# A decoder of twelve layers: keys of the first and last cross attention split in pieces, the middle one with folded key and value weights

## The chip, the cores and the metric

The kernel runs on one core of a Trainium2 chip. The metric is device time in microseconds (us), the median over runs of the whole program. In the profile, PE is TensorE (matmuls), PEld its weight loads, DVE is VectorE, ACT is ScalarE, POOL is GpSimd, and SP is the engine that issues the DMAs (SPq is its queue).

## What is computed

Eight sequences (`NB = 8`) of 100 tokens (`S`) with 128 channels pass through four blocks of self attention (or a state-space layer), cross attention to a context of 1444 rows of 128 channels (`CTX`), and a feed-forward layer. Each sublayer ends in a residual sum and a layer norm. The change touches the three cross attentions named x0, x1 and x3:

```
x0, x3 (16 heads of 8 channels; x0 masked, with biases):
    q, k, v = x Wq, ctx Wk, ctx Wv ;  y = softmax(q k^T) v Wo
x1 (one head of 128 channels):
    y = softmax((x Wq)(ctx Wk)^T / sqrt(128)) (ctx Wv)
```

## The kernel before

Everything is float32 with channels on the partitions: `X` is 128 x 800, sequence after sequence. There is no scheduler. Each engine has its own program, layer after layer (`LAYERS`), and the order on an engine is the order in which its function is written; engines wait for each other through counted semaphores (`of`, `at`).

**x0 and x3** (`cross_*`) run 8 bodies, one for each sequence b. In body b TensorE makes, head by head, `rows_of_queries` of sequence b+1 (L721: scores with queries on rows, from which DVE takes maxima, L1011), `rows_of_keys` of b (L734: scores with keys on rows, exponentiated by ACT, L922) and `product` (L747). Queries and keys are each three bfloat16 parts, laid under one another as rows of one operand. The keys of b+2 are made in body b: `keys` on TensorE in three chunks of 512, 512 and 420 columns (L692, at heads 2, 3, 4), `key_piece` on ACT into `kf` (L886), then the parts. The first part is ACT's (L879 in x3, a piece at a time; L892 in x0, whole), the rest is POOL's `split` (L833, L835, L837, each over all 1444 columns, in x0 after a product with the mask `m01`, L830). `keys_in` on SP (L595) writes the three parts to DRAM and waits until they are there; `operand` (L604, L606) reads them back as rows of `kk` and `qq` in 12 DMAs; behind it in the same queue `maxima` (L618) brings the maxima of b+1 into the operand. The last thing TensorE does in body b is `rows_of_keys(b, 1, 0)`, the first head of b+1, which waits for those maxima (semaphore `mx0`). In x0, SP then issues `context(b, 3)` and `mask(b, 3)`; POOL turns the mask into `m01` and a row of the operand (L819, L822) at the end of its body b.

**x1** (`x1_*`) is a loop over the 8 sequences: key projection (L1630), value projection (L1633), scores (L1641), sums over values (L1649), and the denominators as 12 matmuls with a tile of ones (L1651). DVE copies the values (L1680) and divides (L1683, L1685); ACT copies the keys and exponentiates (L1667). Every buffer is single.

## Time and profile before

| | us |
|---|---|
| median of 3 runs (lowest to highest) | 3055.35 (3051.28 to 3058.22) |
| profiled execution, its own time | 3072.08 |
| its span in the trace | 3070.0 |
| PE busy / DVE busy / ACT busy / POOL busy | 2399.1 / 1884.3 / 1237.2 / 956.7 |
| x0: X ready to X ready | 138.0 to 611.2 |
| x1: X ready to X ready | 880.2 to 1014.5 |
| x3: X ready to X ready | 2523.6 to 2959.2 |

The profile is of one execution, 16.7 us over the median. Its times are measured from the start of the span. "X ready" is where the layer norm's last product (L229) stands. PE is the busiest engine, but busy time is an average over layers with different limits, so the layers are read apart.

### The profile page before, as it was taken

The numbers are of one execution on the slowest core, as the hardware profiler recorded it, in microseconds if no ns is written. First come the engines' busy times: TensorE is split into PE (matmuls) and PEld (weight loads), VectorE is DVE, ScalarE is ACT, GpSimd is POOL, SyncE is SP. The second block draws the span as 40 slices with busy tenths as digits, with TensorE's granted clock in tenths as the row PEclk, the third lists the DMA queues.
The fourth block names the chain that finished last, engine by engine and source line by source line (L and its number), as shares of the span: only waits on it lengthen the run. The fifth ranks groups of instructions, "written<-read, shape, count | busy, mean of one in ns | idle before, by whom it ended". The sixth has DMA issues, their size and how long they took to land. (4 is left out here: it accounts for less than half of the span.)

```text
span 3070.0 us, 45779 instructions
## 1 busy us (share of the span) xinstructions
PE 2399.1 (78%) x18012; PEld 1534.9 (50%) x18012; DVE 1884.3 (61%) x3229; ACT 1237.2 (40%) x2079; POOL 956.7 (31%) x720
## 2 busy tenths in 40 slices
PE   5569898875679567799989999999873336999978
PEld 4436565632248454355545555555542223666743
DVE  5666566347822462576766667667618866666628
ACT  2215454633222234453435454454231111665655
POOL 3024443002400212166545564465531001221103
PEclk8658788975589777899999999999986665998989
DMA  1174645020001001000000000000000007556320
GB/s 71 32 142 87 119 91 95 7 123 0 0 29 62 0 1 30 13 17 24 7 17 7 17 20 11 8 8 7 7 38 1 0 14 129 94 102 97 50 85 25
DMA packets 53114, 129.78 MB, mean 42 GB/s; under 512 B 23684, under 2 KB 23684, under 8 KB 51644
## 3 DMA queue, kind: packets, MB, share of 16 engines
q1 hardware_dynamic: 52924, 127.16, 19.1%
q8 instruction: 130, 2.13, 0.3%
q14 instruction: 60, 0.49, 0.1%
HBM read 105.45 MB, written 20.69 MB: 41 GB/s over the span
## 5 line engine op out<-in xcount | busy, mean ns | idle before, releaser
L2550 POOL TENSOR_TENSOR arena<-arena,weights 120x800 f32<-120x800 f32 (+2 forms) x202 | 397.7, 2010 | 338.7 <-ACT weights L2178 338.7
L922 ACT ACTIVATE weights<-ps 120x400 f32<-120x400 f32 (+1 forms) x768 | 337.2, 502 | 324.2 <-PE ps L734 320.4
L1996 PE MATMUL ps<-arena 128*120 128x400 f32 (+2 forms) x832 | 323.9, 513 | 41.2 <-DVE arena L2364 31.9
L2008 PE MATMUL ps<-arena 120*128 120x400 f32 (+2 forms) x832 | 317.3, 506 | 8.7 <-ACT arena L2188 8.7
L2364 DVE SCALAR_TENSOR_TENSOR arena<-ps,arena 120x800 f32<-120x800 f32 (+2 forms) x208 | 217.1, 1046 | 142.2 <-issue 115.9
L1011 DVE TENSOR_REDUCE squares<-ps 100x1 f32<-100x512 f32 (+1 forms) x384 | 229.0, 652 | 118.7 <-PE ps L721 118.3
L734 PE MATMUL ps<-arena 101*120 101x100 bf16 (+1 forms) x3072 | 241.6, 231 | 65.6 <-DMA arena<-arena 59.8
L734 PEld LDWEIGHTS ps<-arena 101*120 101x120 bf16 (+1 forms) x3072 | 233.2, 148 | 117.6 <-DMA arena<-arena 59.2
L1011 DVE TENSOR_REDUCE residual<-ps 100x1 f32<-100x512 f32 (+1 forms) x384 | 226.6, 650 | 96.3 <-PE ps L721 96.0
L721 PE MATMUL ps<-arena 98*100 98x512 bf16 (+3 forms) x768 | 248.3, 434 | 11.3 <-DVE residual L1011 4.2
L1996 PEld LDWEIGHTS ps<-arena 128*120 128x120 f32 (+2 forms) x832 | 149.8, 185 | 181.9 <-issue 92.9
L2335 DVE TENSOR_REDUCE arena<-arena 120x16 f32<-120x1024 f32 (+2 forms) x104 | 126.0, 1217 | 179.6 <-ACT arena L2165 179.6
L2008 PEld LDWEIGHTS ps<-arena 120*128 120x128 f32 (+2 forms) x832 | 159.8, 193 | 137.0 <-issue 32.4
L2377 DVE TENSOR_TENSOR weights<-weights,arena 120x800 f32<-120x800 f32 (+2 forms) x176 | 209.6, 1191 | 1.7
L1976 PE MATMUL ps<-weights,arena 128*120 128x512 f32 (+2 forms) x416 | 197.2, 611 | 4.5 <-DVE weights L2346 3.3
L747 PE MATMUL ps<-weights,arena 121*9 121x100 f32 (+1 forms) x6144 | 192.3, 261 | 1.6 <-issue 1.0
L2188 ACT ACTIVATE arena<-arena 120x800 f32<-120x800 f32 (+2 forms) x208 | 169.9, 859 | 27.8 <-POOL arena L2550 27.8
L2165 ACT ACTIVATE arena<-ps 120x1024 f32<-120x1024 f32 (+2 forms) x104 | 106.5, 1024 | 110.2 <-PE ps L1976 110.2
L747 PEld LDWEIGHTS ps<-weights,arena 121*9 121x9 f32 (+1 forms) x6144 | 127.3, 93 | 46.7 <-issue 24.3
L721 PEld LDWEIGHTS ps<-arena 98*100 98x100 bf16 (+1 forms) x768 | 86.2, 136 | 111.6 <-issue 50.5
L1424 PE MATMUL ps<-arena,weights 40*128 40x400 f32 x128 | 90.8, 890 | 55.2 <-DVE arena L1574 54.5
L321 PE MATMUL ps<-weights,arena 128*100 128x128 f32 x48 | 17.3, 462 | 146.2 <-DVEq L517 126.6
(377 smaller groups left out, 3932.4 us busy)
## 6 DMA issues: line engine op xcount, KB each, us to landing
arena<-k_parts SPq DMA_DIRECT2D x192, 180.5 KB
arena<-ctx_in SPq DMA_DIRECT2D x24, 722.0 KB, 4.6
k_parts<-arena SPq DMA_DIRECT2D x16, 1083.0 KB, 4.6
arena<-stages_in SPq DMA_DIRECT2D x18, 512.0 KB, 3.8
arena<-mask_in SPq DMA_DIRECT2D x8, 722.0 KB, 8.4
weights<-ctx_in SPq DMA_DIRECT2D x8, 722.0 KB
weights<-packed_in SPq DMA_DIRECT2D x1, 4826.0 KB, 21.6
arena<-q_parts SPq DMA_DIRECT2D x192, 25.0 KB
```

Of the source, the lines that this page charges most:

```text
L721: pe.matmul(PSF[0:S, CHUNK * first + c0:CHUNK * first + c0 + m], CB["qq"][k][0:phase1, h // 2, (h % 2) * S:(h % 2 + 1) * S], CB["kk"][k][0 ...
L734: mm = pe.matmul(PS[0:m, 3 + g, (t % 4) * S:(t % 4 + 1) * S], CB["kk"][k][0:ROWS, h // 2, t0:t0 + m], CB["qq"][k][0:ROWS, h // 2, (h % 2) ...
L747: mm = pe.matmul(PS[SLOT * q:SLOT * q + VW, 7, g * S:(g + 1) * S], CB["v"][b.buf()][0:m, t, h, :], CB[f"pt_{L}"][0:m, h % RING, t, :], sta ...
L922: act.activation(pt[0:rows, 4 * g:4 * g + 4, :].rearrange("p t s -> p (t s)"), PS[0:rows, 3 + g, 0:4 * S], ACT.Exp).then_inc(of(L, "exp"), ...
L1011: dve.tensor_reduce(parts[:, h, j:j + 1], PSF[0:S, CHUNK * first + c0:CHUNK * first + c0 + m], AX, ALU.max) \
L1976: mm = pe.matmul(PS[0:XROWS[t], k + a, :], yt[b % 2][:, XCOL[t]:XCOL[t] + XROWS[t]], B2["wk"][t == LAT][:, 512 * a:512 * a + 512], start=T ...
L1996: mm = pe.matmul(PS[0:XROWS[t], k + a, c:c + UB2], yt[b % 2][:, XCOL[t]:XCOL[t] + XROWS[t]], B2["u"][:, int(t == LAT), a * UB2:(a + 1) * U ...
L2008: mm = pe.matmul(PS[:, a + 2 * (t == LAT), 0:UB2], y[b % 3][0:XROWS[t], t, :], s[0:XROWS[t], pos, a * UB2:(a + 1) * UB2], start=(pos == 0 ...
L2188: act.activation(s[0:m, pos, :], s[0:m, pos, :], ACT.Exp).then_inc(sem("x2_p"), 1)
L2364: dve.scalar_tensor_tensor(s[0:m, pos, :].rearrange("p (h s) -> p h s", h=UH), PSF[0:m, c:c + UW].rearrange("p (h s) -> p h s", h=UH), B2[ ...
L2377: dve.tensor_tensor(rm[0:m], s[0:m, first, :] if j == 0 else rm[0:m], s[0:m, pos, :], ALU.max).then_inc(sem("x2_max"), 1)
L2550: pool.tensor_tensor(a, a, B2["big"][0:XROWS[t]], ALU.subtract).then_inc(sem("x2_sub"), 1)
```

## The change

In x0 and x3 the work on a sequence's keys is cut at the three chunks: POOL's product with the mask and its three steps of the split are issued chunk by chunk, and ACT's first part in x0 too, at heads 4, 5 and 6 instead of once at head 7. The keys of the first two sequences are split as before. In x0, SP issues the DMA of the mask ahead of `keys_in` and not at the end of the body.

In x1 the key projection goes: the scores are (Wk q) times the raw context, where Wk is turned once by TensorE and u = Wk q is made once for all sequences. The context is turned by TensorE (`turn`), the softmax sums are taken over the turned context, and the value weights are applied once to the sum z of all sequences. The denominators are one matmul on a sum that DVE takes over the 12 tiles (`total`). The loop is written out, turned context, exponentials and sums have two buffers and the context has three, of which the first two are loaded before the layer begins. Scores of the next sequence stand ahead of the sums of this one. `f1_sync` waits for the end of x1 instead of its beginning.

```
-                        sync_wait(sp, *at(L, "split", splits(b.k + 2, masked) + 1))
+                        sync_wait(sp, *at(L, "split", split_step(b.k + 2, masked, "mask2")))
...
                 maxima(b, 0, 1)
+                if b.k + 3 < NB:
+                    mask(b, 3)
                 if b.k + 2 < NB:
                     keys_in(b, 2)
...
                     context(b, 3)
-                    mask(b, 3)
...
+            def split(b):
+                batch = b.k + 2
+                def masked_keys(j):
+                    c0, m = KEY_CHUNKS[j]
+                    pool.wait_ge(*at(L, "kf", b.piece(1 + j) + 1))
+                    pool.tensor_tensor(CB["kf"][:, c0:c0 + m], CB["kf"][:, c0:c0 + m], CB["m01"][:, c0:c0 + m], ALU.mult) \
+                        .then_inc(of(L, "split"), 1)
+                def parts(j):
+                    c0, m = KEY_CHUNKS[j]
+                    kf, kp = CB["kf"][:, c0:c0 + m], CB["kp"][:, :, c0:c0 + m]
+                    pool.wait_ge(*at(L, "split_act", 3 * batch + j + 1))
+                    pool.tensor_tensor(kf, kf, kp[:, 0, :], ALU.subtract).then_inc(of(L, "split"), 1)
+                    pool_wait(pool, *at(L, "split", split_step(batch, masked, f"rest{j}")))
+                    pool.tensor_copy(kp[:, 1, :], kf).then_inc(of(L, "split"), 1)
+                    pool.wait_ge(*at(L, "split", split_step(batch, masked, f"second{j}")))
+                    pool.tensor_tensor(kp[:, 2, :], kf, kp[:, 1, :], ALU.subtract).then_inc(of(L, "split"), 1)
+                if masked:
+                    masked_keys(0)
+                    masked_keys(1)
+                parts(0)
+                if masked:
+                    masked_keys(2)
+                parts(1)
+                parts(2)
...
+            def masked_first_part(b, j):
+                act.wait_ge(*at(L, "split", split_step(b.k + 2, masked, f"mask{j}")))
+                if j == 0:
+                    act.wait_ge(*at(L, "kw", b.n(16, 32)))
+                c0, m = KEY_CHUNKS[j]
+                act.activation(CB["kp"][:, 0, c0:c0 + m], CB["kf"][:, c0:c0 + m], ACT.Copy).then_inc(of(L, "split_act"), 1)
...
-                    if more and masked and h == 7:
-                        masked_first_part(b)
...
+                        if more and masked and 4 <= h <= 6:
+                            masked_first_part(b, h - 4)
...
+            for b in range(NB):
+                if b == 2:
+                    x_ready(sp, C_M, 1)
+                if b >= 3:
+                    sp.wait_ge(*at("x1", "scores", 3 * (b - 3) + 3))
+                sp.dma_start(XB["ctx"][b % 3], ctx_in[:, b * CTX:(b + 1) * CTX]).then_inc(of("x1", CTX_IN[b % 3]), 16)
...
+            def turn(b):
+                pe.wait_ge(*at("x1", CTX_IN[b % 3], 16 * (b // 3) + 16))
+                for t, (t0, n) in enumerate(KT_TILES):
+                    if t % 4 == 0 and b:
+                        pe.wait_ge(*at("x1", "vp", 3 * (b - 1) + t // 4 + 1))
+                    mm = pe.transpose(PS[0:n, 3 + t // 4, (t % 4) * 128:(t % 4) * 128 + 128], XB["ctx"][b % 3][:, t0:t0 + n], ident)
+                    if t % 4 == 3:
+                        mm.then_inc(of("x1", "v"), 1)
+            def scores(b):
+                for t, (t0, n) in enumerate(KT_TILES):
+                    if t % 4 == 0 and b:
+                        pe.wait_ge(*at("x1", "exp", 3 * (b - 1) + t // 4 + 1))
+                    mm = pe.matmul(PS[0:n, t // 4, (t % 4) * S:(t % 4 + 1) * S], XB["ctx"][b % 3][:, t0:t0 + n],
+                                   XB["u"][:, b * S:(b + 1) * S], start=True, stop=True)
+                    if t % 4 == 3:
+                        mm.then_inc(of("x1", "scores"), 1)
+            def sums(b):
+                if b:
+                    pe.wait_ge(*at("x1", "o", b))
+                for t, (t0, n) in enumerate(KT_TILES):
+                    if t % 4 == 0:
+                        pe.wait_ge(*at("x1", "vp", 3 * b + t // 4 + 1))
+                        pe.wait_ge(*at("x1", "exp", 3 * b + t // 4 + 1))
+                    mm = pe.matmul(PS[:, 6, 0:S], XB["ct"][b % 2][0:n, t, :], XB["pt"][b % 2][0:n, t, :],
+                                   start=(t == 0), stop=(t == NT - 1))
+                mm.then_inc(of("x1", "pv"), 1)
+            def denominator(b):
+                pe.wait_ge(*at("x1", "t", b + 1))
+                if b:
+                    pe.wait_ge(*at("x1", "rd", b))
+                pe.matmul(PS[:, 7, 0:S], XB["ones"][0:KROWS[0], :], XB["sums"][b % 2][0:KROWS[0], :], start=True, stop=True) \
+                    .then_inc(of("x1", "bc"), 1)
             loaded(pe, "x1_wq")
+            pe.transpose(PS[:, 2, 0:128], w("x1_wk"), ident).then_inc(of("x1", "k"), 1)
...
+            turn(0)
+            pe.wait_ge(*at("x1", "kf", 1))
+            for h in range(2):
+                pe.wait_ge(*at("x1", "qf", h + 1))
+                pe.matmul(bank(6 + h), XB["wkt"], half(XB["q"], h), start=True, stop=True).then_inc(of("x1", "k"), 1)
+            pe.wait_ge(*at("x1", "vzero", 3))
+            for h in range(2):
+                pe.wait_ge(*at("x1", "kf", 2 + h))
+            scores(0)
+            for b in range(NB):
+                if b + 1 < NB:
+                    turn(b + 1)
+                    scores(b + 1)
+                sums(b)
+                denominator(b)
+            pe.wait_ge(*at("x1", "exp", 3 * NB))
+            for h in range(2):
+                pe.wait_ge(*at("x1", "o", NB // 2 * (h + 1)))
+                pe.matmul(bank(h), w("x1_wv"), half(XB["z"], h), start=True, stop=True).then_inc(of("x1", "y"), 1)
...
+            def turned(b):
+                for j, rows in enumerate(KROWS):
+                    dve.wait_ge(*at("x1", "v", 3 * b + j + 1))
+                    if b >= 2:
+                        dve.wait_ge(*at("x1", "pv", b - 1))
+                    dve.tensor_copy(XB["ct"][b % 2][0:rows, 4 * j:4 * j + 4, :].rearrange("p t d -> p (t d)"),
+                                    PS[0:rows, 3 + j, 0:512]).then_inc(of("x1", "vp"), 1)
+            def total(b):
+                dve.wait_ge(*at("x1", "exp", 3 * b + 3))
+                if b >= 2:
+                    dve.wait_ge(*at("x1", "bc", b - 1))
+                dve.tensor_reduce(XB["sums"][b % 2][0:KROWS[0]], XB["pt"][b % 2][0:KROWS[0]].rearrange("p t s -> p s t"), AX, ALU.add) \
+                    .then_inc(of("x1", "t"), 1)
+            def normed(b):
+                dve.wait_ge(*at("x1", "bc", b + 1))
+                dve.reciprocal(XB["rd"], PS[:, 7, 0:S]).then_inc(of("x1", "rd"), 1)
+                dve.wait_ge(*at("x1", "rd", b + 1))
+                dve.wait_ge(*at("x1", "pv", b + 1))
+                dve.tensor_tensor(XB["z"][:, b * S:(b + 1) * S], PS[:, 6, 0:S], XB["rd"], ALU.mult).then_inc(of("x1", "o"), 1)
...
+            dve.wait_ge(*at("x1", "k", 1))
+            dve.tensor_copy(XB["wkt"], PS[:, 2, 0:128]).then_inc(of("x1", "kf"), 1)
+            turned(0)
+            for b in range(NB):
+                if b:
+                    normed(b - 1)
+                if b + 1 < NB:
+                    turned(b + 1)
+                total(b)
+            normed(NB - 1)
+            residual(dve, C_X1, lambda h: dve.wait_ge(*at("x1", "y", h + 1)), bank)
...
-            x_ready(sp, C_M, 1)
+            x_ready(sp, C_X1, 1)
```

The order on TensorE in the middle of x1 before, where one pass of the loop begins at L1630 (`ps` is PSUM, the first name the result):

```order
L1630 MATMUL ps<-arena,weights 128x512 x2
L1630 MATMUL ps<-arena,weights 128x420
L1633 MATMUL ps<-weights,arena 121x128 x4
L1633 MATMUL ps<-weights,arena 120x128 x8
L1637 REGISTER_ALU
L1639 REGISTER_ALU
L1641 ISA
L1641 MATMUL ps<-arena 121x100 x4
L1641 MATMUL ps<-arena 120x100 x8
L1646 REGISTER_ALU
L1647 REGISTER_ALU
L1649 MATMUL ps<-arena 128x100 x12
```

And the same place after (L1672 is `turn`, L1680 `scores`, both of the next sequence; L1692 `sums` and L1700 `denominator`, of this one):

```order
L1672 MATMUL ps<-weights,arena 121x128 x4
L1672 MATMUL ps<-weights,arena 120x128 x8
L1680 MATMUL ps<-arena 121x100 x4
L1680 MATMUL ps<-arena 120x100 x8
L1692 MATMUL ps<-arena 128x100 x12
L1700 MATMUL ps<-arena 128x100
```

Both projections and eleven of the twelve matmuls of the denominator have left the pass; no matmul now follows one whose result ACT or DVE must first turn into its operand.

The order on POOL in one body of x0 before, from the split to the maxima of the next sequence and the mask:

```order
L830 TENSOR_TENSOR arena<-arena 128x1444
L833 TENSOR_TENSOR arena<-arena 128x1444
L835 CAST arena<-arena 128x1444
L837 TENSOR_TENSOR arena<-arena 128x1444
L845 CAST arena<-arena 8x100
```

And after (L851 the product with the mask, L858, L860, L862 the three steps):

```order
L851 TENSOR_TENSOR arena<-arena 128x512 x2
L858 TENSOR_TENSOR arena<-arena 128x512
L860 CAST arena<-arena 128x512
L862 TENSOR_TENSOR arena<-arena 128x512
L851 TENSOR_TENSOR arena<-arena 128x420
L858 TENSOR_TENSOR arena<-arena 128x512
L860 CAST arena<-arena 128x512
L862 TENSOR_TENSOR arena<-arena 128x512
L858 TENSOR_TENSOR arena<-arena 128x420
L860 CAST arena<-arena 128x420
L862 TENSOR_TENSOR arena<-arena 128x420
```

Four instructions have become twelve; the third product stands behind the three steps of the first chunk, and ACT's last first part waits for that product.

## Rows read from the trace of the kernel before

**Rows 1.** Waits of TensorE, bodies of x0, then x3: who, on whom: us, times, longest

```profile
PE ps L734 <- DMA arena<-arena: 37.9, 6, 7.5
...
PE ps L734 <- DMA arena<-arena: 16.2, 6, 4.7
```

**Rows 2.** Stretches: us, PE, PEld, DVE, ACT, POOL busy, granted clock, DMA share, GB/s

```profile
265.85:518.81 252.96, 219.96 (x3281) 159.75 (x3281) 157.82 (x270) 122.02 (x270) 113.14 (x70) 0.86 0.56 104
2644.04:2868.93 224.89, 209.39 (x3281) 152.59 (x3281) 147.35 (x255) 130.93 (x295) 48.71 (x55) 0.93 0.61 98
2687.00:2728.40 41.40, 39.39 (x656) 28.83 (x656) 29.52 (x52) 26.14 (x59) 9.75 (x11) 1.00 0.65 109
```

**Rows 3.** Timeline, a body of x0: start, duration, engine, line, [idle before, releaser]

```profile
280.07 0.69 ACT L886 ACTIVATE arena<-ps,weights 128x512 f32<-128x512 f32 x1 [1.79 <-PE ps L692]
...
285.79 0.61 ACT L886 ACTIVATE arena<-ps,weights 128x420 f32<-128x420 f32 x1 [0.71 <-PE ps L692]
...
286.48 2.74 POOL L830 TENSOR_TENSOR arena<-arena 128x1444 f32<-128x1444 f32 x1 [4.03 <-ACT arena L886]
...
290.79 2.93 POOL L833 TENSOR_TENSOR arena<-arena 128x1444 f32<-128x1444 f32 x1 [1.56 <-ACT arena L892]
...
293.89 1.39 POOL L835 CAST arena<-arena 128x1444 bf16<-128x1444 f32 x1 [0.17 <-POOL arena L833]
...
295.36 2.93 POOL L837 TENSOR_TENSOR arena<-arena 128x1444 bf16<-128x1444 f32 x1
...
298.37 0.39 SPq L595 DMA_DIRECT2D k_parts<-arena  x1
...
318.37 0.85 PE L734 MATMUL ps<-arena 101*121 101x100 bf16 x6 [7.46 <-DMA arena<-arena]
```

**Rows 4.** Timeline, a body of x3

```profile
2746.95 0.55 ACT L879 ACTIVATE arena<-arena 128x420 bf16<-128x420 f32 x1
2747.58 2.93 POOL L833 TENSOR_TENSOR arena<-arena 128x1444 f32<-128x1444 f32 x1 [9.71 <-ACT arena L879]
...
2755.16 0.39 SPq L595 DMA_DIRECT2D k_parts<-arena  x1
```

**Rows 5.** Timeline, small instructions of POOL

```profile
2712.76 0.26 POOL L845 CAST arena<-arena 8x100 bf16<-8x100 f32 x1 [2.24 <-ACT arena L904]
...
2713.09 0.37 POOL L847 TENSOR_TENSOR arena<-arena 8x100 f32<-8x100 f32 x1
```

**Rows 6.** One pass of x1: its stretch as in rows 2, and TensorE's timeline

```profile
904.37:918.86 14.49, 13.43 (x103) 11.79 (x102) 3.12 (x5) 3.22 (x7) 0.00 (x0) 1.00 0.17 51
...
905.16 2.79 PE L1633 MATMUL ps<-weights,arena 128*121 128x128 f32 x24
908.34 2.76 PE L1641 MATMUL ps<-arena 128*121 x24 [0.39 <-PE ps L1633]
911.77 2.92 PE L1649 MATMUL ps<-arena 121*128 121x100 f32 x24 [0.67 <-ACT arena L1667]
914.53 2.84 PE L1651 MATMUL ps<-arena 121*128 121x100 f32 x24
```

**Rows 7.** Groups by line, DVE: count, busy us, mean ns, idle before

```profile
L1680 DVE COPY arena<-ps 120x512 f32<-120x512 f32 x2 | 1.4, 691 | 0.4 <-PE ps L1633 0.4
...
L1683 DVE RECIPROCAL arena<-ps 128x100 f32<-128x100 f32 x1 | 0.8, 784 | 8.7 <-PE ps L1651 8.7
...
L2335 DVE TENSOR_REDUCE arena<-arena 120x16 f32<-120x1024 f32 x64 | 77.3, 1217 | 103.2 <-ACT arena L2165 103.2
```

**Rows 8.** Timeline, x1's first matmuls and its residual sum

```profile
880.87 3.00 PE L1623 MATMUL ps<-x,weights 128*128 128x400 f32 x4 [3.23 <-DVE x L229]
...
1005.65 1.06 DVE L242 TENSOR_TENSOR residual<-arena,x 128x400 f32<-128x400 f32 x2
```

**Rows 9.** Timeline, eight transposes on TensorE in layer a3

```profile
2348.00 0.85 PE L336 MATMUL ps<-weights,arena 100*100 100x100 f32 x8
```

**Rows 10.** DMA issues of the page: KB each, us to landing

```profile
arena<-ctx_in SPq DMA_DIRECT2D x24, 722.0 KB, 4.6
```

More of the change, by code:

```diff
@@ L585, in build, with split_step @@
         q_parts = nc.dram_tensor("q_parts", (3, 128, NB * 2 * S), BF16, kind="Internal").ap()
+        SPLIT_STEPS = {True: ("mask0", "mask1", "rest0", "second0", "third0", "mask2", "rest1", "second1", "third1",
+                              "rest2", "second2", "third2"),
+                       False: tuple(f"{step}{j}" for j in range(3) for step in ("rest", "second", "third"))}
         def splits(batch, masked):
-            return 3 * batch + (max(0, batch - 2) if masked else 0)
+            return 3 * batch if batch < 2 else 6 + len(SPLIT_STEPS[masked]) * (batch - 2)
+        def split_step(batch, masked, step):
+            return splits(batch, masked) + SPLIT_STEPS[masked].index(step) + 1
         def cross_sync(sp, L, c, masked):
@@ L823, in mask, with split_first @@
                     .then_inc(of(L, "mrow"), 1)
[L825 to L832 removed]
+            def split_first():
+                pool.wait_ge(*at(L, "split_act", 6))
@@ L856, in cross_pool @@
             x_ready(pool, c, 1)
-            split(zero, 1)
+            split_first()
             if masked:
@@ L863, in body @@
                 if more:
-                    split(b, 2)
+                    split(b)
                 if following:
@@ L1389, in m1_buffers @@
                 da=[lay.take(T) for _ in range(2)], dbx=[lay.take(T) for _ in range(2)],
-                h=[lay.take(T) for _ in range(2)], hc=[lay.take(T) for _ in range(2)])
-        MB = m1_buffers()
+                h=[lay.take(T) for _ in range(2)], hc=[lay.take(T) for _ in range(2)]), lay.at
+        MB, M1_END = m1_buffers()
         def hcol(a, j, h):
@@ L1607, in x1_buffers @@
             lay = Layout()
-            return dict(q=lay.take(T), y=lay.take(T), ctx=lay.take(CTX), k=lay.take(CTX), v=lay.take(NT, 128),
-                        pt=lay.take(NT, S), ones=lay.take(128), rd=lay.take(S))
+            d = dict(q=lay.take(T), u=lay.take(T), z=lay.take(T), y=lay.take(T), wkt=lay.take(128), ones=lay.take(128), rd=lay.take(S),
+                     ct=[lay.take(NT, 128) for _ in range(2)], pt=[lay.take(NT, S) for _ in range(2)],
+                     sums=[lay.take(S) for _ in range(2)])
@@ L1611, in build @@
+            third = lay.take(CTX)
+            late = Layout(M1_END)
+            d["ctx"] = [late.take(CTX), late.take(CTX), third]
+            return d
         XB = x1_buffers()
+        CTX_IN = ("ctx", "kw", "qw")
         def x1_sync(sp):
-            x_ready(sp, C_M, 1)
-            with sp.Fori(0, NB) as i:
-                sp.wait_ge(*at("x1", "ctx_used", i + 1))
-                sp.dma_start(XB["ctx"], ctx_in[:, bass.ds(i * CTX, CTX)]).then_inc(of("x1", "ctx"), 16)
-        def x1_pe(pe):
+            for b in range(NB):
[4 more added lines that the diff above has]
+                sp.dma_start(XB["ctx"][b % 3], ctx_in[:, b * CTX:(b + 1) * CTX]).then_inc(of("x1", CTX_IN[b % 3]), 16)
@@ L1658, in x1_act @@
                 act.activation(half(XB["q"], h), bank(h), ACT.Copy).then_inc(of("x1", "qf"), 1)
-            act.sem_inc(of("x1", "exp"), 1)
-            with act.Fori(0, NB) as i:
-                for j, (c0, n) in enumerate(KEY_CHUNKS):
-                    act.wait_ge(*at("x1", "k", i * 3 + (j + 1)))
-                    act.activation(XB["k"][:, c0:c0 + n], PSF[:, c0:c0 + n], ACT.Copy).then_inc(of("x1", "kf"), 1)
-                for j in range(3):
-                    act.wait_ge(*at("x1", "scores", i * 3 + (j + 1)))
-                    rows = KROWS[j]
-                    act.activation(XB["pt"][0:rows, 4 * j:4 * j + 4, :].rearrange("p t s -> p (t s)"),
+            for h in range(2):
+                act.wait_ge(*at("x1", "k", 2 + h))
+                act.activation(half(XB["u"], h), bank(6 + h), ACT.Copy).then_inc(of("x1", "kf"), 1)
@@ L1669, in x1_act, with x1_pool @@
             norm_act(act, C_X1)
[L1671 to L1686 removed]
+        def x1_pool(pool):
+            x_ready(pool, C_M, 1)
+            pool.memset(XB["ones"], 1.0).then_inc(of("x1", "vzero"), 1)
+            for k in range(2):
+                pool.wait_ge(*at("x1", "vzero", k + 1))
+                pool.memset(XB["pt"][k][96:128].rearrange("p t s -> p (t s)"), 0.0).then_inc(of("x1", "vzero"), 1)
```

74 lines of the change are left out of this document (14 added, 60 removed).

## The prediction

> **What bounds the kernel now.** I read the waits of TensorE in x0 and x3 first. It waits little, except once in each of six bodies of each layer: L734 on a DMA into the arena, 37.9 us in all in x0 and 16.2 us in x3 [rows 1]. That is `rows_of_keys(b, 1, 0)`, the last step of a body, on the maxima of the next sequence. The timeline shows why they are late. In x0 the last chunk of `kf` is there at 286.40; POOL multiplies (2.74), waits for ACT's first part, and makes the other parts until 298.29; SP issues `keys_in` at once, waits for it, issues `operand`, and only then, behind it in the same queue, the maxima; TensorE goes on at 318.37, after 7.46 us of nothing [rows 3]. From the end of the split to that point it is 20.1 us, all of it on the path that ends the body. In x3 the same chain starts when ACT's last first part ends at 2747.50 and POOL's steps end at 2755.1 [rows 4].
>
> The second cost is the clock. The x3 body from 2687.00 to 2728.40 has a granted clock of 1.00 (2.4 GHz) throughout and takes 41.40 us with a wait of its own of 1.7 us, so about 39.7 us is a body without wait at full clock. The five bodies from 265.85 to 518.81 in x0 take 252.96 us at a mean of 0.86; without their waits (37.9 less the first, 6.1, makes 31.8) and without 5 x 39.7 there remain 22.7 us, or 4.5 a body. In x3, five bodies of 224.89 us at 0.93, less 13.7 of waits and 198.5, leave 12.7 us, or 2.5 a body [rows 1, 2]. These are matmuls at 1.2 GHz after the wait.
>
> x1 is another case: TensorE is busy 13.43 of the 14.49 us of a pass at clock 1.00, DVE 3.12, ACT 3.22, POOL nothing [rows 6]. It is bound by TensorE's own work, with waits of 0.39 and 0.67 us for the scores' and the sums' operands.
>
> **x3, part by part.** POOL's three steps over 1444 columns (2.93, 1.39, 2.93) become nine over chunks. Small instructions cost 0.37 and 0.26 us at 100 columns [rows 5], so a line through both sizes gives, for 512 columns, 1.16 and 0.61, and for 420, 0.98 and 0.53 [rows 3, 5]. A chunk's three steps with their gaps (0.17 and 0.08 [rows 3]) take 3.2 us, the last chunk's 2.7. The chunks come about 3.3 us apart, so POOL keeps up, and the last one ends about 2.85 us after ACT's last first part: 2750.35 and not 2755.07, 4.7 us earlier. The longest wait was 4.7, so all 16.2 us go [rows 1]. Nothing in between absorbs it: DRAM write, `operand` and maxima follow one another. Of the clock's excess, six bodies of 2.5, I take two thirds, since the body after 2728.4 lost clock after a wait of only 1.7. **x3: 16 + 11 = 27 us.** Bounds: 14 (waits alone, some left) and 31.
>
> **x0, part by part.** POOL gains by starting at the second chunk (about 283.7, midway between the two copies shown), and loses by twelve fixed costs. Its line: product of chunk 1 until 284.8, three steps of chunk 0 until 288.1, product of chunk 2 until 289.1 (0.93 us for 420 columns), steps of chunk 1 until 292.4, of chunk 2 until 295.2, against 298.29 [rows 3, 5]. That is 3.1 us. ACT now makes a first part at heads 4, 5 and 6, where it also copies keys; that pushes the last copy by some 0.4 us (my estimate), so 2.7 remain. At head 6 ACT waits for POOL's third product, some 0.5 to 1 us with the exponentials of that head behind it and TensorE's next `rows_of_keys` behind those. That costs nothing as long as the body ends in a wait for the maxima, which it still does: 6.3 us a body before, 3 or so after. If that cover were gone it would cost about 1 us a body. So the waits give 6 x 2.7 = 16 us. The excess of 4.5 a body should move towards x3's 2.5, which had waits of this size: 6 x 2 = 12, of which I take 8. **x0: 24 us.** Bounds: 10 (ACT's delay counts in full) and 43 (the excess goes whole).
>
> The DMA of the mask moves ahead of `keys_in` and waits for the third product, at about 289; it is 6 us ahead of `keys_in`, like a context's 4.6 us to landing [rows 10], so I cost it at nothing; if it overlapped the DRAM write it would cost 1 to 2 us a body. Queued behind its wait are `keys_in` and everything after, but `keys_in` needs a later step of the same split. POOL makes the mask's row after the next maxima instead of at the start of the next body, where nothing waits for it.
>
> **x1, part by part.** A pass loses L1630 (what is left of the 14.49 us, about 2.6) and 11 of the 12 matmuls of L1651 (2.84 for 24 instructions, so 2.6). The 12 value matmuls (L1633, 24 instructions, 2.79) become 12 transposes. A transpose is one instruction where a float32 matmul is two: eight of 100 columns took 0.85 us, 0.106 each [rows 9], and an instruction of L1633 with 128 columns 0.116. Twelve cost 1.4 us; the bounds are 1.3 and the 2.79 of full matmuls. Scores (2.76) and sums (2.92) stay, one matmul of two instructions comes (0.24) [rows 6]. With 0.3 us for some sixteen waits a pass is 7.6 us instead of 14.49.
>
> Can the others keep up? DVE has after each denominator a reciprocal (0.78), a small product, three copies of 0.69, and `total`: 1200 elements, about 1.4 us by L2335's 1217 ns for 1024 [rows 7]. That ends 5.0 us after the denominator before, 2.3 us before the next one needs it. ACT has 1.5 us a pass. A context takes 4.6 us to land [rows 10] and is issued two passes ahead. All lie beside TensorE.
>
> The opening: projection of q from 880.87, 3.0 us [rows 8], the first transposes at half clock 2.8, u 2.7, a copy by ACT 0.6, first scores between 2.76 and 5.5, say 4.1: until 894.2. Eight passes without the last one's turn and scores are 8 x 7.6 - 4.2 = 56.6, until 950.8. Division 1.3, y 0.8, the residual's second half 0.57: 953.5. Before, it was 1006.7 [rows 8]. **x1: 53 us.** Bounds: 42 (transposes at 2.79) and 56.
>
> **Sum.** 27 + 24 + 53 = 104 us of the profiled execution's 3072.08, which makes 2968. That execution was 16.7 us above the median of before, so off the median it is 3055.35 - 104 = 2951 us. By the bounds of the terms, 2925 to 2989.
>
> **Rivals.** *x1 at half clock.* TensorE would be busy with matmuls 5.9 of 7.6 us and with transposes 1.4; were the transposes no activity for the clock, the engine could fall to 1.2 GHz, and a pass of 2 x 7.3 + 0.3 = 14.9 us would give x1's gain back entirely: 3055 - 51 = 3004 us. For it: x1's clock of 1.00 was measured at 93% matmul busy. Against it: the matmuls of a pass stand together for 5.9 us, and the x3 body at clock 1.00 had a wait of 1.7 us in it, longer than a row of transposes [rows 2, 6]. Chance 0.09. The Trainium skill (TensorE: Matmul & The Clock Gate, Part 4: PE-mode transpose) says that a transpose doesn't count as the engine being busy in the way a matmul does; by that rule the first scores would run at 1.2 GHz and the time would lie 1 to 3 us above mine, and at worst it would be this rival's. No row here tells what transposes do to the clock.
>
> *The keys give nothing.* The split ends earlier but the maxima are no earlier, because `operand` or the DRAM write takes longer in its new place, or a new wait stands at head 6. Then only x1 counts: 3055 - 53 = 3002 us. Against it: both steps of the chain follow on a semaphore with DMA engines that are idle just before. Chance 0.09.
>
> *Slower: DVE's total.* `total` reads its 12 summands 400 bytes apart; every reduction in the trace reads neighbours. Over 3.7 us (1.4 + 2.3) it sets the pass. A pass then is R + 3.9, and x1 is even at R = 10.6 us. The whole is slower from R = 10.6 + 51/8 = 17 us, 14 ns an element against 1.2 for neighbours [rows 7]. Chance 0.02 for that, 0.05 for R over 3.7 with a gain left, such as 2985 us at 8 us. The Trainium skill (SBUF — State Buffer, Door 1: The DMA port swizzle) holds that fp32 elements over four apart cost a penalty for each new line of 16 bytes, without a figure for DVE; twice 1.4 us would still be hidden. No row here has such a reduction.
>
> **How the numbers follow.** My forecast has 0.75, the three rivals 0.09, 0.09 and 0.07. The prediction is 2951 us. The range must take in the forecast's 2925 to 2989 and half of what stands at 3002 to 3004: 2922 to 3001 leaves about 0.2 out. A measurement of this kernel tells 0.2% (6 us) from no change. Faster takes in all cases but the last rival's tail and a mishap: 0.96; within 0.2%, 0.01; slower, 0.03.
>
> **What would show it.** x1 should have a pass of about 7.6 us at clock 1.00, transposes of about 0.12 us each, `total` of 1.4 us, and end near 73 us after it begins. In x3 the wait of L734's successor on the DMA should be gone, bodies about 40 to 42 us; in x0 it should be 2 to 4 us, with the split ending some 9 us after the last copy of keys instead of 11.9. I am wrong if x1's pass is over 9 us, if x0's bodies still end in waits of 6 us, or if the clock in x3 stays at 0.93 without the waits.

## The result and the profile after

| | before | after |
|---|---|---|
| median (lowest to highest), us | 3054.53 (3051.28 to 3058.22), 4 runs | 2933.22 (2928.02 to 2942.54), 4 runs |
| ratio, 95% interval | | 0.9606 (0.9576 to 0.9636) |
| profiled execution, its span | 3072.08, 3070.0 | 2937.51, 2935.7 |
| x0, X ready to X ready | 472.2 | 444.5 |
| x1 | 133.3 | 69.0 |
| x3 | 434.5 | 404.2 |

In this table and below, a layer runs from the first L229 of the layer before to its own; the table of before counts to the end of the second L229, so its ends lie 1 us later. The three layers gave 27.7 + 64.3 + 30.3 = 122.3 us, and the medians differ by 121. The two profiled executions are 134 us apart; the other 12 us lie in layers that the change does not touch (x2 1093.8 and 1085.8), and x2 was between 1085.8 and 1116.8 in all the traces of this study. It isn't counted for the change.

x0 and x3 vary by themselves too. With the code of before, x0 took 472.2 and 461.6 us and x3 434.5 and 445.1 (this trace and that of e1 below); with the changed code, x0 took 433.0 to 444.5 in seven traces and x3 403.3 to 405.8. So the 27.7 and 30.3 us are those of one pair of traces, and each is known only to some 10 us. x1 varies by 1.5 us at most.

TensorE's waits in x0 after the change, grouped (L745 was L734) [rows 1]. In x3 no such row is left.

```profile
PE ps L745 <- DMA arena<-arena: 14.0, 6, 3.3
```

Stretches of the changed kernel, columns as in rows 2: bodies of x0, from one L745 behind the wait to the next, five bodies of x3 together, and last one pass of x1 [rows 2, 6].

```profile
260.82:303.18 42.36, 39.22 (x657) 28.96 (x657) 31.99 (x56) 24.51 (x56) 23.98 (x22) 0.98 0.72 143
303.18:349.71 46.53, 44.74 (x657) 32.66 (x657) 31.55 (x54) 24.59 (x56) 23.99 (x22) 0.87 0.60 112
349.71:397.46 47.75, 45.35 (x656) 32.88 (x656) 31.54 (x54) 24.59 (x56) 23.99 (x22) 0.86 0.61 109
397.46:445.47 48.01, 45.37 (x657) 32.90 (x657) 31.55 (x54) 24.59 (x56) 24.00 (x22) 0.86 0.60 109
445.47:492.51 47.04, 43.64 (x656) 31.89 (x656) 31.54 (x54) 24.59 (x56) 13.76 (x20) 0.89 0.53 86
2516.75:2715.03 198.28, 196.36 (x3284) 144.70 (x3282) 147.35 (x257) 130.70 (x296) 54.13 (x85) 1.00 0.64 113
867.70:874.44 6.74, 6.74 (x65) 6.74 (x63) 5.06 (x6) 1.51 (x3) 0.00 (x0) 1.00 0.36 115
```

These bodies of x3 run at clock 1.00, 39.7 us a body. In x0 the waits have become short, but the clock of 0.86 to 0.89 is still there in four of the five bodies.

POOL and ACT in the body of x0 that answers to rows 3 (L920 copies keys, L928 makes the first parts).

```profile
272.60 1.09 POOL L851 TENSOR_TENSOR arena<-arena 128x512 f32<-128x512 f32 x1 [1.83 <-ACT arena L920]
273.64 1.15 POOL L858 TENSOR_TENSOR arena<-arena 128x512 f32<-128x512 f32 x1
...
275.11 0.61 ACT L920 ACTIVATE arena<-ps,weights 128x420 f32<-128x420 f32 x1 [0.89 <-PE ps L703]
...
277.73 0.55 ACT L928 ACTIVATE arena<-arena 128x420 bf16<-128x420 f32 x1 [0.30 <-POOL arena L851]
...
282.55 0.98 POOL L862 TENSOR_TENSOR arena<-arena 128x420 bf16<-128x420 f32 x1
```

The last copy of keys ends at 275.72 and the split at 283.53, 7.8 us later, where it was 11.9 [rows 3]. ACT waits only 0.30 us for the third product.

TensorE at the opening of x1, one pass, and DVE in that pass [rows 6, 8].

```profile
852.05 2.99 PE L1707 MATMUL ps<-x,weights 128*128 128x400 f32 x4 [3.03 <-DVE x L229]
854.87 1.47 PE L1672 MATMUL ps<-weights,arena 128*121 128x128 f32 x12
856.18 1.51 PE L1712 MATMUL ps<-arena 128*128 128x400 f32 x4
858.38 2.74 PE L1680 MATMUL ps<-arena 128*121 128x100 f32 x24 [0.69 <-ACT arena L1735]
...
867.70 1.49 PE L1672 MATMUL ps<-weights,arena 128*121 128x128 f32 x12
869.03 2.67 PE L1680 MATMUL ps<-arena 128*121 128x100 f32 x24
871.53 2.84 PE L1692 MATMUL ps<-arena 121*128 121x100 f32 x24
874.21 0.39 PE L1700 MATMUL ps<-arena 121*128 121x100 f32 x2
```

```profile
867.90 0.78 DVE L1773 RECIPROCAL arena<-ps 128x100 f32<-128x100 f32 x1 [2.18 <-PE ps L1700]
868.72 0.26 DVE L1776 TENSOR_TENSOR arena<-ps,arena 128x100 f32<-128x100 f32 x1
868.89 1.87 DVE L1761 COPY arena<-ps 121x512 f32<-121x512 f32 x3
870.69 2.31 DVE L1768 TENSOR_REDUCE arena<-arena 121x100 f32<-121x1200 f32 x1
```

TensorE has no wait in a pass. Its rows overlap: the transposes have a duration of 1.49 us, but the scores start 1.33 us after them, the sums 2.50 after the scores, and the denominator 2.68 after the sums.

### The profile page after: what moved, and what is told of

Same layout as the page of the kernel before. It is cut to its first block and busy times, and to the rows that moved or that the text cites. A ratio compares the mean times of both kernels' runs of the same rounds, so it can differ in the third digit from the quotient of the medians.

```text
span 2935.7 us, 45101 instructions
## 1 busy us (share of the span) xinstructions
PE 2321.6 (79%) x17701; PEld 1480.0 (50%) x17701; DVE 1892.0 (64%) x3237; ACT 1225.3 (42%) x2069; POOL 975.7 (33%) x807
## 3 DMA queue, kind: packets, MB, share of 16 engines
q8 instruction: 133, 2.18, 0.4%
## 5 line engine op out<-in xcount | busy, mean ns | idle before, releaser
L745 PEld LDWEIGHTS ps<-arena 101*120 101x120 bf16 (+1 forms) x3072 | 227.5, 143 | 74.5 <-DMA arena<-arena 17.1
L745 PE MATMUL ps<-arena 101*120 101x100 bf16 (+1 forms) x3072 | 236.8, 227 | 25.9 <-DMA arena<-arena 20.0
L758 PE MATMUL ps<-weights,arena 121*9 121x100 f32 (+1 forms) x6144 | 186.4, 256 | 1.8 <-issue 1.1
## 6 DMA issues: line engine op xcount, KB each, us to landing
arena<-k_parts SPq DMA_DIRECT2D x192, 180.5 KB
```

The source lines that it names most:

```text
L745: mm = pe.matmul(PS[0:m, 3 + g, (t % 4) * S:(t % 4 + 1) * S], CB["kk"][k][0:ROWS, h // 2, t0:t0 + m], CB["qq"][k][0:ROWS, h // 2, (h % 2) ...
L758: mm = pe.matmul(PS[SLOT * q:SLOT * q + VW, 7, g * S:(g + 1) * S], CB["v"][b.buf()][0:m, t, h, :], CB[f"pt_{L}"][0:m, h % RING, t, :], sta ...
```

## The experiments

Ratios are to the kernel before on the same chip, with their 95% interval. The kernel before took 3071.6 us on the chip of e1 to e4, 3069.18 on that of e5 to e8 and 3064.91 on that of e9 to e12, where the result above has 3054.53. So an expected time of the whole program is to be compared with the ratio: 0.001 is 3 us, and the changed kernel stands at 0.9606. Differences of a few us are read from the layer in the trace, since the whole program varies by more.

**The parts alone.** `e1_x1_only` is the kernel before with all of the change to x1 and nothing of x0 and x3; `e2_keys_only` is the reverse.

> The kernel before with only x1 changed (folded key weights, turned context, sum by DVE, value weights last, contexts in three buffers). My theory, that the three layers gain separately: x1 from X ready to X ready takes 69 us and not 133, x0 and x3 stay at 472 and 434, and the time falls by 64 us, to about 2990. The rival, that part of the 121 us lies between the parts (the early context loads, the clock carried from one layer to the next): below 55 us or above 72.

> The kernel before with only the keys of x0 and x3 cut into chunks, and the mask's DMA ahead. My theory: x0 falls by 28 us and x3 by 30, x1 stays, and the time falls by 58 us, to about 2996; the two halves sum to the whole change. The rival, that x3's clock is an accident of the execution that was profiled: less than 48 us, with waits at the end of x3's bodies back in some of them.

Measured: x1 alone 3008.73 us, 0.9781 (0.9746 to 0.9816), x1 69.0 us. Keys alone 3003.35, 0.9793 (0.9742 to 0.9844), x0 440.8 and x3 403.3. The ratios multiply to 0.958, the whole has 0.9606 (0.9576 to 0.9636): the parts add up within the noise, and x1 takes 69.0 us with and without the other.

One part of the first expectation failed. With their code untouched, x0 took 461.6 us and x3 445.1 in e1, where I had expected 472 and 434. The waits of TensorE in the six bodies are nearly those of before (39.3 against 37.9 us in x0, 16.3 against 16.2 in x3). What differs is the clock; for x0 the table further down gives it.

**Where in SP's queue the maxima stand.** `e3_swap_before` changes the kernel before, `e4_swap_after` the changed one:

```
                     keys_in(b, 2)
+                if b.k + 1 < NB:
+                    maxima(b, 1, 0)
+                if b.k + 2 < NB:
                     sync_wait(sp, *at(L, "t", b.n(3 * H, 3 * (H // 2))))
                     operand(b, 2, 0)
-                if b.k + 1 < NB:
-                    maxima(b, 1, 0)
```

> The kernel before, with one step of SP's order changed in x0 and x3: the three DMAs of the next sequence's maxima stand ahead of the twelve of operand and not behind them. Nothing of the split is changed. My theory, that the body ends in a wait only because the maxima are queued behind operand: the waits of L734 on the DMA go (37.9 and 16.2 us), the clock follows, and the time falls by 54 to 95 us, as much as by cutting the keys or more. The rival, that the split itself is what ends last: operand of the sequence after next is then the late one, the next body begins with a wait of L721 of 2 to 6 us, and the time falls by less than 30 us.

> The changed kernel with the same step of SP's order changed. My theory: x3 has no wait left, so it stays at 404 us; in x0 the six waits (14.0 us in all) go and the clock's excess of some 4 us a body with them, and the time falls by a further 14 to 35 us, to 2898 to 2919. The rival, that x0's bodies are at half clock for another reason than the wait: 14 us or less, with a granted clock that stays at 0.89.

Measured: 3073.67, 1.0024 (0.9991 to 1.0058), and 2962.56, 0.9667 (0.9614 to 0.972), so the swap gains nothing before and is no gain after, where x0 took 443.2 and x3 went from 404.2 to 427.4. Waits of x0 in the first of them:

```profile
PE ps L722 <- DMA arena<-residual: 19.1, 3, 6.9
PE ps L722 <- DMA arena<-squares: 18.4, 3, 7.9
```

The 37.9 us of rows 1 stand there again, as 37.5 and one step later: `rows_of_queries` (L722) at the start of the next body now waits for `operand`. My theory, that the maxima were late only because they were queued behind it, fell. The operand itself is late.

**The chain behind the split, shortened.** `e8_q_first` (changed kernel) and `e9_q_first_before` (kernel before): six of the twelve DMAs of `operand` read the queries' parts and need nothing of the split, so they go ahead of it.

```
-                    keys_in(b, 2)
                     sync_wait(sp, *at(L, "t", b.n(3 * H, 3 * (H // 2))))
-                    operand(b, 2, 0)
+                    operand(b, 2, 0, "q")
+                    keys_in(b, 2)
+                    operand(b, 2, 0, "k")
```

> The changed kernel, with the six q_parts DMAs of `operand` issued ahead of `keys_in` and not between its k_parts DMAs. Theory (the wait at the end of a body of x0 is the chain from the split over DRAM write and twelve operand DMAs to the maxima, each DMA 0.47 us of SP's queue): SP issues the query part while the split runs (free from 279.5, split done 283.5), so the maxima are issued 2.8 to 3.9 us earlier, the waits of L745 in x0 (14.0 us in six, 1.2 to 3.3 each) fall to under 2 us in all, and x0 gives at least 12 us: 432 or less instead of 444.5. x3 has no wait left and stays at 404. If the clock's excess of 4 us a body hangs on these waits, another 10 to 20 us come: x0 at 410 to 422. Rival 1 (the excess is not from this wait): x0 at 430 to 432. Rival 2 (the chain is bound by the landing of the DMAs and not by their issue): waits stay at 1 to 3 us and x0 at 442 to 445. The whole: 2933 less 12 to 34 by the theory, 2933 by rival 2.

> The kernel before, with nothing but the query part of `operand(b, 2, 0)` issued ahead of `keys_in`. The split is not cut, so it ends 11.9 us after the last keys as before. In the changed kernel the same edit moved the maxima 3.3 us forward. Theory (any 3 us taken from the chain are worth the same, wherever in it they are taken): the waits of L734 in x0 fall from 6.3 to 2.5 to 3 a body and in x3 from 2.7 to none, as the cut split did; x0 about 440 to 446 instead of 472, x3 about 404 to 408 instead of 434.5, whole 2996 to 3006. Rival (with the split later, SP's wait for the split and not its issue bounds the chain, so that the queries gain nothing): x0 472, x3 434. Second rival (a wait of 2.5 us leaves the clock's excess of 4 us): x0 near 450.

Measured: e8 2920.32 (2916.77 to 2924.38), 0.9517 (0.9475 to 0.9559), x0 412.9, x3 406.4: **faster than both kernels**, its interval is clear of the changed kernel's (0.9576 to 0.9636). The waits of x0 came to 4.3 us in all, where I had expected under 2. e9 3021.26, 0.986 (0.9779 to 0.9942), x0 450.2, x3 404.2: x3 is where the theory had it, x0 is not, since its waits fell from 6.3 to 4.2 us a body only. SP in one body, first of the changed kernel, then of e8 (L605 is the DRAM write, L614 and L616 `operand`, L628 the maxima; in e8 L614 the query part, L620 the key part, L631 the maxima):

```profile
283.62 0.40 SPq L605 DMA_DIRECT2D k_parts<-arena  x1
288.17 0.32 SPq L614 DMA_DIRECT2D arena<-k_parts  x1
288.54 1.56 SPq L616 DMA_DIRECT2D arena<-q_parts  x1
...
296.28 2.01 SPq L628 DMA_DIRECT2D arena<-arena  x3
```

```profile
279.66 3.62 SPq L614 DMA_DIRECT2D arena<-q_parts  x6
283.65 0.38 SPq L605 DMA_DIRECT2D k_parts<-arena  x1
288.12 3.93 SPq L620 DMA_DIRECT2D arena<-k_parts  x6
292.16 0.72 SPq L624 DMA_DIRECT2D arena<-squares  x1
293.00 2.06 SPq L631 DMA_DIRECT2D arena<-arena  x3
```

And the first and the last of the five bodies of x0 in e8, from one wait's end to the next:

```profile
260.84:300.63 39.79, 39.21 (x656) 28.87 (x657) 31.68 (x55) 24.51 (x56) 24.03 (x22) 1.00 0.63 132
...
420.87:461.37 40.50, 39.21 (x657) 28.88 (x657) 31.75 (x55) 24.52 (x56) 13.80 (x20) 1.00 0.52 94
```

The chain in its parts, means over the six bodies of x0, from the DRAM write's issue to the end of TensorE's wait:

| us | write until first key read | until the maxima's issue | until TensorE goes on | sum |
|---|---|---|---|---|
| before | 5.06 | 7.46 | 6.33 | 18.86 |
| changed | 4.97 | 7.31 | 6.57 | 18.85 |
| e8 | 4.85 | 3.83 | 8.55 | 17.23 |
| e9 | 4.93 | 3.80 | 8.05 | 16.78 |

Two things are to be read here. The cut split leaves this chain as it was; it starts it 4 us earlier. And in e8 the maxima are issued 3.5 us earlier but TensorE goes on only 1.6 us earlier. The trace has no landing time for the maxima, but it has the load of the 16 DMA engines about the time of their issue (columns as in rows 2, the last two are DMA share and GB/s), first in the changed kernel, then in e8:

```profile
292.00:298.00 6.00, 6.00 (x107) 4.62 (x97) 4.96 (x9) 2.59 (x6) 5.82 (x2) 1.00 1.06 125
```

```profile
292.00:298.00 6.00, 6.00 (x108) 4.62 (x99) 4.96 (x9) 2.59 (x6) 5.82 (x2) 1.00 1.07 134
```

The share is 1.06 and 1.07: all 16 engines are taken in both. The six DMAs of key parts have 180.5 KB each, the six of query parts 25 KB each. So the maxima stand behind DMA engines that are full of key parts, and issuing them earlier moves their landing by less; that this is what takes 2 us back is an inference from the share. The waits fall from 14.0 to 4.3 us.

A body of e8 less its wait is 39.31 us in all five. That gives what the clock cost in every other one, as its length less its own wait less 39.31 (five bodies of x0 each; the waits are the six before and behind them). e1 has the code of before in x0; e2, e5, e6, e7, e10 and e12 have the changed kernel's:

| | waits of TensorE, us | clock's cost a body, us | sum |
|---|---|---|---|
| before | 5.0 to 7.5 | 5.8, 5.1, 4.0, 6.9, 2.9 | 24.6 |
| e1 | 5.2 to 7.1 | 1.8, 2.2, 5.9, 1.6, 2.5 | 13.9 |
| e9 | 3.3 to 5.1 | 5.2, 1.7, 2.3, 2.2, 1.2 | 12.6 |
| changed | 1.2 to 3.3 | 0.0, 5.5, 6.1, 6.2, 4.4 | 22.3 |
| e2 | 1.9 to 2.9 | 3.1, 3.1, 1.5, 0.4, 6.2 | 14.3 |
| e5 | 2.1 to 2.8 | 1.5, 4.6, 2.7, 7.3, 3.2 | 19.3 |
| e6 | 1.9 to 3.8 | 0.0, 1.6, 1.5, 1.5, 3.1 | 7.7 |
| e7 | 1.3 to 3.5 | 4.7, 4.3, 0.0, 3.1, 3.3 | 15.3 |
| e10 | 1.5 to 3.5 | 0.0, 1.5, 2.7, 1.5, 1.5 | 7.2 |
| e12 | 2.1 to 4.8 | 0.0, 3.0, 4.6, 4.4, 4.6 | 16.6 |
| e8 | 0.4 to 1.2 | 0.0 in all five | 0 |

Small gaps other than the wait are in these figures: one of 1.03 us in the 6.9 of before, one of 1.30 in the 7.3 of e5, one of 0.38 in the 0.4 of e2.

So the 31.6 us of x0 between the changed kernel's trace and e8's are 9.7 of waits and 22.3 of clock, within 0.4. Against the other six traces with the changed kernel's x0 (433.0 to 441.4 us) e8 gains 20 to 29. What the clock takes does not follow the length of the wait: one of 2 us can cost as much as one of 7 us, and one and the same code lost 7.2 to 22.3 us in five bodies. It was zero in each of the six bodies behind a wait of at most 1.2 us, but also behind waits of 1.31 (e7), 2.09 (e12), 2.18 (e6) and 2.22 us (e10), so that the runs show no length from which on it costs. The last of these bodies:

```profile
261.82:303.22 41.40, 39.19 (x656) 28.89 (x656) 31.56 (x54) 24.50 (x56) 24.00 (x22) 1.00 0.67 129
```

**Turning the context.** `e5_turn_matmul` and `e6_turn_four` change the changed kernel's `turn`:

```
-mm = pe.transpose(PS[...], XB["ctx"][b % 3][:, t0:t0 + n], ident)
+mm = pe.matmul(PS[...], XB["ctx"][b % 3][:, t0:t0 + n], ident, start=True, stop=True)      # e5
+for _ in range(4):                                                                       # e6
+    mm = pe.transpose(PS[...], XB["ctx"][b % 3][:, t0:t0 + n], ident)
```

> The changed kernel, with the context in x1 turned by a full float32 matmul with the identity (two instructions a tile) in place of a transpose (one). Theory: TensorE is the bound of x1 and a transpose costs half of a matmul; a pass goes from 6.74 by 12 x 0.111 to 8.1 us, x1 from 69.0 to 79 to 80, the whole from 2933 to 2943 or 2944, clock of x1 1.00. Rival (a pass is bound by the chain over DVE or ACT and TensorE has slack): x1 stays at 69 to 71.

> The changed kernel, with each transpose of x1 done four times into the same place. TensorE then has 48 transposes of 0.111 (5.3 us) and matmuls of 5.4 us in a pass. Theory (transposes hold the clock as matmuls do): clock 1.00 in x1, pass 6.74 + 36 x 0.111 = 10.7 us, x1 101 us, whole 2965. Rival (transposes are no activity for the clock; the rule of the Trainium skill, TensorE: Matmul & The Clock Gate, Part 4: PE-mode transpose): the granted clock falls under 1 in the rows of transposes and the scores behind them; a pass of 12 us with the scores alone at half clock, up to 21 with everything; x1 111 to 170 us, whole 2975 to 3034.

Measured: e5 2963.63, 0.9647 (0.9582 to 0.9712), x1 79.4 us, pass 8.05. e6 2982.36, 0.973 (0.9671 to 0.9788), x1 100.7 us. One pass of e6:

```profile
876.74:887.41 10.67, 10.67 (x100) 10.67 (x99) 5.34 (x6) 1.51 (x3) 0.00 (x0) 1.00 0.22 69
```

In x1 both came out at the theory's number. As a whole, by ratio, e5 is 12 us and e6 38 us slower than the changed kernel, where x1 alone gives 10 and 32. TensorE bounds x1, a transpose costs half of a matmul with the identity, and with 5.3 of 10.67 us of a pass in transposes the clock is 1.00. The Trainium skill's rule that a transpose doesn't count as activity (TensorE: Matmul & The Clock Gate, Part 4: PE-mode transpose) would have shown here; for these float32 transposes the trace disagrees with it. The gaps of e7 below say that it would have shown: in four passes there TensorE stood idle for 2.1 to 3.0 us and ran at half clock behind each of these waits, while here 5.3 us of every pass are transposes.

**DVE's total.** `e7_total_three` puts two more such reductions, into scratch, ahead of `total`. `e12_total_near` lets it read neighbours:

```
-XB["pt"][b % 2][0:KROWS[0]].rearrange("p t s -> p s t")
+XB["pt"][b % 2][0:KROWS[0]].rearrange("p t s -> p (t s)").rearrange("p (s t) -> p s t", t=NT)
```

> The changed kernel, with two more reductions like `total` ahead of it in each pass of x1 (into scratch). A strided reduction took 2.31 us. Theory (my rival's mechanism in the prediction: DVE's chain from denominator to denominator sets the pass once the reductions are long): DVE has 2.8 us from the reciprocal to the reductions, 6.9 us of reductions, and TensorE's denominator with two hand-overs, 0.4 to 0.6: a pass of 10.2 us (10.8 by the R + 3.9 of the prediction), x1 69.0 + 7 or 8 x 3.5 = 93 to 98 us, whole 2958 to 2962. Rival (the other engines hide it, since exponentials and totals have two buffers): x1 under 80 us.

> The changed kernel, with `total` in x1 reading 12 neighbouring numbers for each result and not 12 that lie 400 bytes apart; it sums other numbers, so that the output of x1 is not the reference's. Theory (the stride is what made the reduction 2.31 us and not the 1.4 of the prediction): 1.4 to 1.5 us each, x1 unchanged at 69.0 since DVE has 1.6 us of slack a pass. Rival (the shape, 100 results of 12, is what costs): 2.3 us again.

Measured: e12 one run, 2945.47 us, x1 69.0; the row is

```profile
875.28 1.39 DVE L1768 TENSOR_REDUCE arena<-arena 121x100 f32<-121x1200 f32 x1
```

So the stride costs 2.31 instead of 1.39 us, and all of it is hidden. e7: 2986.85, 0.9745 (0.9682 to 0.9808), x1 100.6 us, passes of 10.3 to 10.7 from one reciprocal on DVE to the next. TensorE there:

```profile
885.97 0.47 PE L1700 MATMUL ps<-arena 121*128 121x100 f32 x2 [0.72 <-DVE arena L1771]
886.27 1.49 PE L1672 MATMUL ps<-weights,arena 128*121 128x128 f32 x12
...
895.94 0.75 PE L1700 MATMUL ps<-arena 121*128 121x100 f32 x2 [2.99 <-DVE arena L1771]
896.48 2.80 PE L1672 MATMUL ps<-weights,arena 128*121 128x128 f32 x12
```

The slow rival's mechanism is real: with reductions of 6.6 to 6.7 us the pass is theirs plus 3.6 to 4.1, and the prediction had 3.9. x1 came out 2.6 us above my range for it, and the whole, by ratio, 42 us above the changed kernel where I had expected 25 to 29. Behind the wait of 2.99 us the same twelve transposes take 2.80 us, half clock; behind 0.72 they take 1.49.

**The order in x1, and the mask.** `e10_x1_order` and `e11_mask_late`, both on the changed kernel:

```
-                if b + 1 < NB:                   # e10; on DVE total(b) ahead of turned(b + 1)
-                    turn(b + 1)
-                    scores(b + 1)
                 sums(b)
                 denominator(b)
+                if b + 1 < NB:
+                    turn(b + 1)
+                    scores(b + 1)
...
-                if b.k + 3 < NB:                 # e11; again behind context(b, 3)
-                    mask(b, 3)
```

> The changed kernel, with `sums` and `denominator` of a sequence ahead of `turn` and `scores` of the next in x1, and on DVE `total` ahead of the copies of the next turned context. Theory (the order of the loop hides the hand-overs from TensorE): the sums then wait for the last exponentials of their own sequence (0.5 us and two hand-overs) and the denominator may wait for `total` (2.31 us, about as long as the sums), 0.7 to 1.2 us a pass: pass 7.4 to 8 us, x1 75 to 79 us, clock still 1.00 as waits of this size left it in x1 before. Rival (no order matters, TensorE bound): x1 69 to 70. Rival 2 (the waits drop the clock): x1 over 85.

> The changed kernel, with the DMA of the mask back at the end of SP's body in x0. Theory (the mask's place is worth nothing as long as it lands before the split of the next body): issued at about 299, landed by 304, needed by POOL's `m01` before about 322: x0 stays at 441 to 446 and the waits at 1 to 3 us. Rival (POOL, which makes the row of the mask after the maxima at the end of its body, now waits for the DMA there and starts the next body's work late): x0 450 or more. Whole 2933 by the theory.

Measured: e10 2951.45, 0.961 (0.9545 to 0.9674), x1 72.9, pass 7.23. The order is worth 0.5 us a pass and not 0.7 to 1.2, since the sums start with the first exponentials (855.86) before ACT begins the last (856.06); TensorE waits only for `total`, 0.24 us. e11 2955.22, 0.9657 (0.9581 to 0.9732), x0 **457.9**: here my theory was plainly wrong, and x0 came out where the rival had it. POOL, ACT and TensorE in it:

```profile
318.92 5.09 POOL L829 TENSOR_SCALAR arena<-arena 128x1444 f32<-128x1444 int32 x1 [19.28 <-DMA arena<-mask_in]
324.19 5.14 POOL L832 TENSOR_SCALAR residual<-arena,weights 2x1444 bf16<-2x1444 f32 x1 [0.18 <-DMA arena<-squares]
...
330.94 2.14 POOL L850 TENSOR_TENSOR arena<-arena 128x512 f32<-128x512 f32 x2 [0.18 <-POOL arena L884]
332.06 0.63 ACT L927 ACTIVATE arena<-arena 128x512 bf16<-128x512 f32 x1 [7.60 <-POOL arena L850]
...
333.14 1.04 PE L744 MATMUL ps<-arena 101*120 101x100 bf16 x8 [7.80 <-ACT weights L955]
```

SP issues the mask at 310.27 (I had said 299), POOL waits for it and needs 10.4 us for `m01` and the row, so that the first product of the split comes at 330.94. ACT stands before its first part with the exponentials queued behind it, and TensorE behind those: 38.1 us in five waits. Before the change the same late mask was harmless. There, in the body that answers to this one, POOL was done with it and with the maxima at 334.74 and then stood idle for 3.62 us, until the last keys let it begin its one product at 338.36; the cut split needs the mask two chunks earlier, and ACT's first part stood at head 7 and not at head 4.

## Why the prediction was right, point by point

I forecast 2951 us with a range of 2922 to 3001 and got 2933.22: inside the range and 18 us under the forecast. Chances and sign were on the right side. The mechanisms held (x1 bound by TensorE, the split on the path that ends a body); three sizes and one zero were off.

**x1: 53 forecast, 64.3 measured.** This is the term that was off by most. 5 of the 11 us are the loop, 51.5 us (860.96 to 912.46) and not 56.6, since a pass took 6.74 and not 7.6. I added durations of rows, but rows of one engine overlap; start to start, scores are 2.50 and not 2.76, sums 2.68 and not 2.92, transposes 1.33 and not 1.4. The 0.3 us for sixteen waits was nothing, but for 1.2 us in the last pass. Another 4.4 us are the opening. From the start of q until the first scores are done it took 8.9 us, not 13.3: the clock was up at the end of q, so that transposes, u and scores ran at full speed. That is in part luck: in e4, e7, e10 and e11, with the same opening, the transposes ran at half clock, as forecast, and it took 10.4 us. And the closing norm, which I had left as it was, took 1.7 us less: DVE waited 5.04 us for its last step and not 6.73.

**Transposes.** 0.116 forecast, 0.111 measured start to start. The rival of half clock fell in e6 in a harder case than the change itself.

**`total`.** 1.4 forecast, 2.31 measured. e12 shows that the 1.4 was right for neighbours and the stride is the difference, a factor of 1.7. The Trainium skill (SBUF — State Buffer, Door 1: The DMA port swizzle) names such a penalty; the row agrees in direction and gives the size. It was hidden, as the prediction said for twice 1.4. `total` ends at 873.00 and the denominator begins at 874.21, so the pass has room until about 3.5 us; by e7 (6.74 less 3.6) it is 3.1. The prediction gave 3.7, for a pass of 7.6.

**x3: 27 forecast, 30.3 measured.** All 16 us of waits went, as forecast, and in one body the split ends 2.83 us after ACT's last first part (2672.52 to 2675.35), where 2.85 was forecast. Two thirds of the clock's excess was too careful: the five bodies without a wait have a clock of 1.00, and all of it went. Against e1's x3 of 445.1 us, with the same waits, it would be 41: how large the excess was before is a matter of the execution. e9 got the same 404 without cutting the split, though in x0 it took only 2.1 us off the chain and the longest wait of x3 was 4.7; why that was enough in x3 is left open.

**x0: 24 forecast, 27.7 measured, with two errors in it.** *The waits fell by 23.9 us and not 16.* The split gained 4.1 us and not 2.7. POOL's rows overlap by 0.04 to 0.05 each too, it began 3.1 and not 2.7 us ahead of the last keys, and ACT's extra copies did not delay the keys visibly. *The clock gave 2.3 us and not 8* in this pair of traces (24.6 to 22.3). The two errors nearly cancelled, and that is luck. The step that the runs don't bear out is "the excess of 4.5 a body should move towards x3's 2.5, which had waits of this size": it took the excess as a function of the wait's length, and the table above shows that it isn't. Whether 8 us was a bad size is another question. With the same code the excess was 24.6 and 13.9 us before, and 7.2 to 22.3 (14.7 in the mean of seven traces) after. The changed kernel's own trace has the largest of the seven, and the trace of before the larger of two. What the clock gives in x0 is left open within some 10 us; that the waits gave 24 is not, since they come to 13.4 to 16.1 us in all seven and to 37.9 and 39.3 before.

**ACT at head 6.** Forecast 0.5 to 1 us of waiting without consequence, measured 0.30.

**The mask "at nothing".** The cost was right, the reason incomplete. In its new place it costs nothing, but it isn't free to stay: in e11 the piecewise split without it gives x0 only 14 of the 28 us, and against e1's x0 of 461.6 only 4. I looked for what is queued behind the moved DMA and not for who starts to need its result earlier, which is ACT, since its first part moved from head 7 to head 4.

**The rival "the keys give nothing"** fell, because `operand` and the DRAM write kept their length: the chain took 18.86 us before and 18.85 after.

## What to carry to other kernels

Price a row of matmuls from start to start, not by its duration, wherever rows follow closely. When a chain of DMAs ends in a wait, look for its members that don't need the chain's data and issue them first, and count at the landing what that gains. When a first consumer is moved forward, follow everything it reads, not only what was moved with it. The clock's loss behind a wait can't be priced by the wait's length: with waits of some 2 us it was anything from nothing to 6 us a body, and only where the waits were 1.2 us or less, or gone, was it nothing every time. So the last microseconds of a wait can be worth more than the first. And before a term that hangs on the clock is read from one trace, look at the same layer in a second one: code that nobody had touched moved by 10.6 us in e1.

## What the runs showed of the hardware that was not expected

- A float32 transpose of a 128x121 tile takes 0.111 us (36 more of them added 3.93 us to a pass) and holds the clock at 1.00 with half of the pass in transposes.
- After the engine had stood for 2.1 to 3.0 us in e7, the transposes took 2.80 us instead of 1.49; after 0.24 us (e10) and 0.72 or 0.84 us (e7) they did not slow down.
- A reduction on DVE over 12 numbers 400 bytes apart takes 1.9 ns an element (2.31 us for 1200), over neighbours 1.2 (1.39 us).
- Six DMAs fewer between write and maxima: the maxima were issued 3.5 us earlier, TensorE went on 1.6 us earlier (e8 against the changed kernel), with the DMA share at 1.06 and 1.07 from 292 to 298 us.
